# The first attention on two 64-row tiles of the array: seven products instead of nine, value products in halves, the first unit projected directly, and no loops

## The chip, the cores and the metric

The kernel runs on one core of one Trainium2 chip. The metric is the device time of one execution in microseconds (us), as the median over several executions. A core has TensorE (PE in the profile, with its weight loads as PEld), VectorE (DVE), ScalarE (ACT), GpSimd (POOL) and SyncE (SP), which here only issues DMAs. They run side by side and meet at semaphores.

## The reference

Two transformer layers on 2 sequences of 1024 tokens with 128 features. The change is in the first attention alone:

```python
q = (x @ Wq.T).reshape(B, S, 16, 8).transpose(0, 2, 1, 3)   # 16 heads of 8 features
k = x @ Wk.T                                                 # one key and one value for all heads
v = x @ Wv.T
dist = softmax(einsum('bhqd,bkd->bhqk', q, k) / sqrt(8))
att  = einsum('bhqk,bkd->bhqd', dist, v)
x = x + att                                                  # x before: layernorm(x)
```

Behind it come a mixture of 8 experts, a second attention (16 heads, Taylor features, causal) and a feed-forward layer, all in float32 accuracy.

## The kernel before

The 2048 tokens are 4 chunks of 512. Four heads of one chunk make a **unit**: 16 units, 4 for each chunk, and a unit has 8 key tiles of 128 keys (`kt`).

To get float32 accuracy from bfloat16 matmuls, a query and a key value are split in three bfloat16 parts (high, middle, low), and 9 products of parts are stacked along the contraction: 8 features times 9 products are 72 rows, three more rows hold the negated maximum of each query, and the stack is padded with zeros to 96 rows (`STACK`). So each matmul of scores (line 373) or for a maximum (line 360) has 96 rows of contraction and takes the whole array of 128 rows. The stacked queries lie in `arena`; DMAs put them there (`copies`, lines 718 to 723: nine of 128 KB for a chunk, one for each product, each into 8 partitions), after GpSimd has zeroed rows 64 to 95 (`zeros`).

Each unit runs this pipeline:

- **Maxima.** For each query tile and head (16 items a unit) two matmuls against all 1024 keys fill a pair of PSUM banks; VectorE reduces 128x1024 to 128x1 (line 594). Two pairs of banks take turns.
- **Negated maxima.** VectorE negates, GpSimd makes three bfloat16 parts, TensorE transposes them (line 390), ScalarE copies them to `neg_t` (line 526), and one DMA puts them into the stack (line 727). The scores of a unit wait for it.
- **Scores and exponentials.** For each key tile four matmuls (one a head, line 373) into two PSUM banks in turn, and four exponentials of 128x512 on ScalarE (line 519). A score matmul waits for the exponential two before it, since they share a bank.
- **Values.** For each key tile four matmuls in four 32-column tiles of the array (line 380), float32, 512 columns each. In the trace each is two MATMUL records.
- **Result.** ScalarE copies the sums out (line 532), TensorE transposes them (line 404), VectorE divides and adds to `x` (lines 608 to 614).

The order on each engine is written out by hand: TensorE's in `unit`, which takes the maxima of the coming unit (from its item `EARLY` = 4 on) between the score matmuls. Most units run in hardware loops (`Fori`), so that one piece of code serves many units. Before the first unit come the layer norm of all four chunks, the projections, the splits and the copies.

Of the kernel before, what the change touches and what calls it, by code (L numbers as in the profile page):

```python
# [22 lines left out]
P = 128  # L23
# [14 lines left out]
UNITS = CHUNKS * GROUPS  # L38
STACK = 96
SCALE0 = float(1.0 / np.sqrt(DH0))  # L40

PRODUCTS0 = [(n // 3, n % 3) for n in range(9)]
MROW = DH0 * len(PRODUCTS0)

# [137 lines left out]
def build(nc, x_in, wq0, wk0, wv0, marks0, rw, rb, gate_w, up_w, down_w, wqk1, wv1, wo1, g1, wg2, wu2, wd2, out):  # L182
    ctx = ExitStack()
    with ctx:
# [3 lines left out]
        def sem(name):  # L188
# [7 lines left out]
            "parts": sb("parts", [P, 4, 3, CH], BF16),  # L196
# [9 lines left out]

        arena = sb("arena", [STACK, UNITS * HG * CH], BF16)

# [33 lines left out]
        def router_products(pe, tiles):  # L242
# [3 lines left out]
            for t in tiles:  # L246
# [4 lines left out]
        first_attention(nc, ctx, sb_first, sem, b, norms, norm_banks, banks, pair_banks, arena, split,  # L251
                        router_products, w_up, s_exp_w, s_gu, probs, work, ident16,
                        s_x, s_w0, x_dram, wq0, wk0, wv0, marks0,
# [9 lines left out]

        y_sb = sb("y_sb", [P, PAIRS + 1, SEQ])
# [7 lines left out]
def first_attention(nc, ctx, sb, sem, b, norms, norm_banks, banks, pair_banks, arena, split_ops, router_products, w_up,  # L272
                    s_exp_w, s_gu, probs, work, ident16,
                    s_x, s_w0, x_dram, wq0, wk0, wv0, marks0, later_loads):

    x, xnT, ident = b["x"], b["xnT"], b["ident"]

    q_op = arena[:, :].rearrange("r (u h n) -> r u h n", u=UNITS, h=HG)
    q_rows = arena[:, :].rearrange("r (c m) -> r c m", c=CHUNKS)
    k_op = sb("k_op", [STACK, TOKENS], BF16)  # L280
    v_op = sb("v_op", [P, TILES, 32])
    wq_sb, wk_sb, wv_sb = sb("wq0_sb", [P, P]), sb("wk0_sb", [P, STACK]), sb("wv0_sb", [P, DH0])


    k_marks = sb("k_marks", [STACK, 3])
    q_parts = b["parts"]
    k_high, k_middle = (sb(f"k_{n}", [STACK, CH], BF16) for n in ("high", "middle"))
    q_rest = work[:, 0:CH]
    k_rest = work[0:STACK, CH:2 * CH]
    tops = sb("tops", [P, UNITS, TPC, HG])  # L290
    zero = sb("zero", [P, TPC, HG])
    neg, neg_rest = sb("neg", [P, TPC, HG]), sb("neg_rest", [P, TPC, HG])
    neg_parts = sb("neg_parts", [P, TPC, 3, HG], BF16)
    neg_t = sb("neg_t", [3 * HG, CH], BF16)
# [5 lines left out]
    s_zeroed, s_const = sem("s_zeroed"), sem("s_const")  # L300
    s_qproj, s_qhi, s_qrest, s_qmid, s_qlo = (sem(f"s_q_{n}") for n in ("proj", "hi", "rest", "mid", "lo"))
    s_kproj, s_khi, s_krest, s_kmid, s_k = (sem(f"s_k_{n}") for n in ("proj", "hi", "rest", "mid", "op"))
    s_copied = [sem("s_copied0"), sem("s_copied1")]
    COPIES = 16 * len(PRODUCTS0)
    s_vproj, s_v = sem("s_vproj"), sem("s_v")

    s_mx, s_red = sem("s_mx"), sem("s_red")  # L310
    s_neg, s_nhi, s_nrest, s_nmid, s_nparts = (sem(f"s_n_{n}") for n in ("neg", "hi", "rest", "mid", "parts"))
# [4 lines left out]


    with nc.Block() as block:
        MAXES = TPC * HG


        PROJECT_K, PROJECT_Q = 3, 6


        NORM_TURNS, NORM_RSTDS = (3, 4, 6), (1, 2, 5)
        K_HIGH, Q_HIGH, K_MIDDLE = 5, 9, 11
        EARLY = 4
        EXPS = HG * KT

        def score_bank(u, h):  # L330

            if isinstance(u, int) and u == UNITS - 1 and h >= 2:
                return pair_banks[h - 2][:, 1, :]
            return banks[h % 2][:, :]

        @block.tensor
        def _(pe):
            def project_k(c):

                pe.wait_ge(norm.done, c + 1)  # L340
                if c:
                    pe.wait_ge(s_krest, c)
                nc.tensor.matmul(banks[3][0:STACK, :], wk_sb[:], xnT[:, CH * c:CH * (c + 1)],
                                 start=True, stop=True).then_inc(s_kproj, 1)

            def project_q_v(c):
                if c:
                    pe.wait_ge(s_qrest, c)
                nc.tensor.matmul(banks[2][:, :], wq_sb[:], xnT[:, CH * c:CH * (c + 1)], start=True, stop=True).then_inc(s_qproj, 1)
                for k in range(TPC):  # L350
                    mm = nc.tensor.matmul(banks[c % 2][:, DH0 * k:DH0 * (k + 1)],
                                          xnT[:, CH * c + P * k:CH * c + P * (k + 1)], wv_sb[:], start=True, stop=True)
                mm.then_inc(s_vproj, 1)

            def maximum(u, i, half, bt):

                t, h = i // HG, i % HG
                if half == 0 and not (isinstance(u, int) and u == 0 and i < 2):
                    pe.wait_ge(s_red, u * MAXES + i - 1)
                mm = nc.tensor.matmul(pair_banks[i % 2][:, half, :], q_op[:, u, h, P * t:P * (t + 1)],  # L360
                                      k_op[:, bt * SEQ + half * CH:bt * SEQ + (half + 1) * CH], start=True, stop=True)
                if half:
                    mm.then_inc(s_mx, 1)

            def scores(u, kt, h, bt):

                if isinstance(u, int) and u == UNITS - 1 and (kt or h >= 2):
# [3 lines left out]
                elif not (isinstance(u, int) and u == 0 and kt == 0 and h < 2):  # L371
                    pe.wait_ge(s_exp, u * EXPS + HG * kt + h - 1)
# [34 lines left out]
            def unit(u, bt, bt_1, bt_2, first=False):  # L407

                u_is_last = isinstance(u, int) and u == UNITS - 1
                if u_is_last:  # L410
                    pe.wait_ge(s_red, UNITS * MAXES)
# [1102 lines left out]
```

## Time and profile before

| | before |
|---|---|
| median of 3 runs | 1083.3 us (1082.77 to 1083.42) |
| the profiled execution | 1080.62 us |
| its span, first to last instruction | 1078.6 us |
| busy in the span: PE, DVE, ACT, POOL | 975.4, 666.3, 596.6, 93.8 us |
| granted TensorE clock, mean | 0.941 |

The table of busy times is an average over stages with different limits. The first attention takes about the first 487 us of the span; the experts, the second attention and the feed-forward layer follow. A clock of 1.0 is 2.4 GHz, 0.5 is 1.2 GHz.

### The profile page before, as it was taken

To read this page: it belongs to the slowest core of one execution; us is meant where nothing else is said; L and a number is where in the kernel's file an instruction comes from. 1 tells how busy PE (TensorE), PEld (TensorE's weight loads), DVE (VectorE), ACT (ScalarE), POOL (GpSimd) and SP (SyncE) were. 2 spreads that over 40 slices of the span, in tenths; PEclk is the share of its full clock that TensorE was granted. 3 is DMA by queue.
4 is the path that set the end of the run, shared out by engine and by line. 5 is a ranking of instruction groups with operands and counts; after the bars stand their busy time and mean duration, and the time that the engine had idled before them with its cause. 6 is when DMAs were issued, how large, how long until landed. Compare 5 with 4: busy or idle time off the path is not lost. (4 is left out here: it accounts for less than half of the span.)

```text
span 1078.6 us, 17107 instructions
## 1 busy us (share of the span) xinstructions
PE 975.4 (90%) x5144; PEld 434.2 (40%) x5144; DVE 666.3 (62%) x1146; ACT 596.6 (55%) x1016; POOL 93.8 (9%) x147
## 2 busy tenths in 40 slices
PE   3459999999999999978999995799899899989998
PEld 2202222222222222226888882233233363333386
DVE  6467787777878778665655573355456456545533
ACT  3116777777777777773222233467567527656631
POOL 5100000000000000030131302000000000000000
PEclk9658999999999999988999995799899899989999
DMA  2553000000000000012010107523242222400001
GB/s 57 61 65 38 1 0 0 0 1 2 1 1 0 1 0 1 2 30 67 16 29 15 29 1 87 65 32 45 33 49 32 32 32 33 55 7 0 0 1 40
DMA packets 31412, 25.91 MB, mean 24 GB/s; under 512 B 3536, under 2 KB 31120, under 8 KB 31376
## 3 DMA queue, kind: packets, MB, share of 16 engines
q1 hardware_dynamic: 31376, 25.44, 16.2%
q8 instruction: 22, 0.36, 0.1%
q14 instruction: 14, 0.11, 0.1%
HBM read 6.88 MB, written 1.05 MB: 7 GB/s over the span
## 5 line engine op out<-in xcount | busy, mean ns | idle before, releaser
L594 DVE TENSOR_REDUCE tops<-pair 128x1024 f32 (+1 forms) x256 | 303.8, 1220 | 80.5 <-PE pair L360 79.6
L519 ACT ACTIVATE probs<-bank 128x512 f32<-128x512 f32 x496 | 277.0, 596 | 101.3 <-PE bank L373 96.3
L1225 ACT ACTIVATE probs<-pair 128x1024 f32<-128x1024 f32 x192 | 151.2, 812 | 107.3 <-PE pair L1105 106.8
L373 PE MATMUL bank<-arena,k_op 96*128 (+1 forms) x496 | 191.5, 390 | 12.5 <-DMA arena<-neg_t 6.8
L360 PE MATMUL pair<-k_op,arena 96*128 96x512 bf16 x512 | 179.7, 397 | 20.2 <-DVE tops L594 10.4
L1121 PE MATMUL bank<-probs,v_sb 128*64 128x512 f32 (+3 forms) x768 | 169.5, 522 | 0.0
L380 PE MATMUL bank<-probs,v_op 128*32 128x512 f32 x1024 | 138.2, 612 | 3.6 <-ACT probs L519 2.4
L373 PEld LDWEIGHTS bank<-arena,k_op 96*128 96x128 bf16 x496 | 48.1, 97 | 193.0 <-ACT probs L519 144.2
L1317 DVE TENSOR_SCALAR probs<-probs 128x1024 f32<-128x1024 f32 (+3 forms) x160 | 86.4, 540 | 39.3 <-ACT probs L1225 37.7
L1105 PE MATMUL pair<-arena 96*128 (+4 forms) x384 | 98.6, 340 | 6.9 <-DMA arena<-parts 6.4
L798 PE MATMUL pair<-x_parts,w_parts 128*128 128x512 f32 x384 | 98.8, 407 | 4.1 <-DVE work L881 2.5
L853 ACT ACTIVATE work<-pair 128x512 f32<-128x512 f32 x64 | 38.1, 598 | 104.9 <-PE pair L798 104.9
L1312 DVE SCALAR_TENSOR_TENSOR probs<-probs,w_down 128x256 f32<-128x256 f32 x128 | 53.9, 421 | 60.2 <-ACT probs L1225 58.1
L798 PEld LDWEIGHTS pair<-x_parts,w_parts 128*128 128x128 f32 x384 | 71.2, 192 | 18.6 <-DVE work L881 2.9
L360 PEld LDWEIGHTS pair<-k_op,arena 96*128 (+1 forms) x512 | 45.6, 100 | 63.9 <-DVE tops L594 22.4
L881 DVE TENSOR_TENSOR work<-work,pair 128x512 f32<-128x512 f32 x64 | 43.6, 685 | 41.3 <-ACT work L853 41.3
L1105 PEld LDWEIGHTS pair<-arena 96*128 (+1 forms) x384 | 29.2, 100 | 97.5 <-issue 82.3
L1121 PEld LDWEIGHTS bank<-probs,v_sb 128*64 128x64 f32 x768 | 38.9, 137 | 63.8 <-issue 45.5
L809 PEld LDWEIGHTS bank<-w_down,work 128*128 128x128 f32 x512 | 62.1, 192 | 2.8 <-issue 0.4
L809 PE MATMUL bank<-w_down,work 128*128 128x128 f32 x512 | 62.3, 275 | 0.0
L1094 PE MATMUL bank<-wv_sb,xnT 128*128 (+1 forms) x256 | 41.8, 312 | 19.3 <-DMA arena<-parts 18.0
L1094 PEld LDWEIGHTS bank<-wv_sb,xnT 128*128 128x128 f32 x256 | 35.5, 214 | 38.7 <-issue 32.0
(139 smaller groups left out, 743.4 us busy)
## 6 DMA issues: line engine op xcount, KB each, us to landing
arena<-parts SPq DMA_DIRECT2D x132, 128.0 KB, 4.6
x<-x_in SPq DMA_DIRECT2D x4, 256.0 KB, 3.2
w_up<-gate_w SPq DMA_DIRECT2D x8, 128.0 KB, 2.0
w_up<-up_w SPq DMA_DIRECT2D x8, 128.0 KB, 2.2
w_down<-down_w SPq DMA_DIRECT2D x8, 128.0 KB, 2.2
out<-x SPq DMA_DIRECT2D x4, 256.0 KB, 2.3
w_down<-wqk SPq DMA_DIRECT2D x12, 64.0 KB, 4.6
wv_sb<-wv SPq DMA_DIRECT2D x1, 512.0 KB, 3.9
```

The costliest lines, as they stand in the source:

```text
L360: mm = nc.tensor.matmul(pair_banks[i % 2][:, half, :], q_op[:, u, h, P * t:P * (t + 1)], k_op[:, bt * SEQ + half * CH:bt * SEQ + (half + 1 ...
L373: nc.tensor.matmul(score_bank(u, h), k_op[:, bt * SEQ + P * kt:bt * SEQ + P * (kt + 1)], q_op[:, u, h, :], start=True, stop=True).then_inc ...
L380: mm = nc.tensor.matmul(banks[2][32 * h:32 * h + 32, :], v_op[:, bt * KT + kt, :], probs[:, 2 * (kt % 2) + h // 2, h % 2, :], start=(kt == ...
L519: nc.scalar.activation(probs[:, 2 * (kt % 2) + h // 2, h % 2, :], score_bank(u, h), ACT.Exp, scale=SCALE0).then_inc(s_exp, 1)
L594: nc.vector.tensor_reduce(tops[:, u, i // HG, i % HG:i % HG + 1], pair_banks[i % 2][:, :, :], axis=AX.XY, op=ALU.max).then_inc(s_red, 1)
L798: mm = nc.tensor.matmul(pair_banks[f][:, m, :], split.w[:, slot, wp, DFF0 * m + P * f:DFF0 * m + P * (f + 1)], split.x[:, xp, CH * c:CH * ...
L809: mm = nc.tensor.matmul(banks[c % 2][:, P * t:P * (t + 1)], hidden[:, c % 2, f, P * t:P * (t + 1)], w_down[:, slot, f, :], start=(f == 0), ...
L1094: mm = nc.tensor.matmul(banks[2][:, P * k:P * (k + 1)], xnT[:, col:col + P], wv_sb[:, bass.ds((g - PAIRS * bt) * P, P)], start=True, stop= ...
L1105: mm = nc.tensor.matmul(pair_banks[i % 2][:, h, q0:CH], qk_op[:, 1, head, P * kt:P * (kt + 1)], qk_op[:, 0, head, CH * c + q0:CH * (c + 1) ...
L1121: mm = nc.tensor.matmul(banks[c][DV1 * h:DV1 * (h + 1), q0:CH], v_sb[:, kt, DV1 * h:DV1 * (h + 1)], probs[:, i % 4, h, q0:CH], start=(kt = ...
L1225: nc.scalar.activation(probs[:, i % 4, :, q0:CH], pair_banks[i % 2][:, :, q0:CH], ACT.Square, bias=1.0, scale=0.25).then_inc(s_square, 1)
L1317: mm = nc.vector.tensor_scalar(tile[:, :, q0:CH], tile[:, :, q0:CH], 1.0, None, ALU.add)
```

## The change

1. **Seven products and two row tiles.** The products (2, 1) and (2, 2) are dropped. 8 times 7 are 56 rows; with the three rows of the negated maximum a head needs 59 rows (`KROWS`), so two heads of a unit stand above each other, one in rows 0 to 58 and one in rows 64 to 122 (`ROWS` = 64, `row_tile`). Heads 0 and 1 take the lower 64 rows, heads 2 and 3 the upper. A score matmul and a maximum matmul use 64 rows each, and their order is such that each score matmul is followed by a maximum matmul of the other half of the rows (`ITEM_HEADS`). The keys are stacked in both halves.
2. **Values in blocks of 256 columns.** The four value matmuls of a key tile become four of 256 columns after the second score matmul and four after the fourth.
3. **First unit projected directly.** Its stacked queries are computed by two matmuls with stacked weights (`wq0_first`) and split on the spot into `q_first`, as the keys are, without a DMA.
4. **Copies in lots.** A chunk now needs 14 copies of 64 KB. Chunk 0's are issued half by SP and half by ACT; those of chunks 1, 2 and 3 in two lots in units 1 and 2, 4 and 5, 8 and 9. The zeroing is gone. The negated maxima go by two DMAs a unit in place of one.
5. **Later preparation.** The norm of chunks 2 and 3, the projections of keys, values and queries of the later chunks move into units 0 to 7 (`MIDDLE`), at key tiles 3 to 6. `EARLY` is 8.
6. **Unrolled.** All 16 units are written out on all engines. The negation moves from VectorE into GpSimd's first step. The loads for the experts are issued in unit 12.

```diff
+HEAD_TILES = 2
+ROWS, SLOTS = P // HEAD_TILES, HG // HEAD_TILES
-PRODUCTS0 = [(n // 3, n % 3) for n in range(9)]
+PRODUCTS0 = [(0, 0), (0, 1), (1, 0), (0, 2), (2, 0), (1, 1), (1, 2)]
 MROW = DH0 * len(PRODUCTS0)
+KROWS = MROW + MARKS
...
+    EARLY = 8
+    FIRST_HEADS = (0, 2, 1, 3)
+    ITEM_HEADS = (2, 0, 3, 1)
+    NORM_UNIT = {0: 2, 1: 3}
+    MIDDLE = {0: ("query", 1), 1: ("turn", 2), 2: ("turn", 3), 3: ("query", 2), 4: ("key", 2), 5: ("key", 3),
+              6: ("value", 1), 7: ("query", 3)}
+    COPY_UNIT = {1: 1, 4: 2, 8: 3}
...
-                nc.tensor.matmul(score_bank(u, h), k_op[:, bt * SEQ + P * kt:bt * SEQ + P * (kt + 1)],
-                                 q_op[:, u, h, :], start=True, stop=True).then_inc(s_sc, 1)
+                nc.tensor.matmul(score_bank(u, h), k_op[row_tile(h, KROWS), key:key + P], query_rows(u, h, KROWS),
+                                 start=True, stop=True).then_inc(s_sc, 1)
...
+                cols = slice(HALF_CH * half, HALF_CH * (half + 1))
                 for h in range(HG):
-                    mm = nc.tensor.matmul(banks[2][32 * h:32 * h + 32, :], v_op[:, bt * KT + kt, :],
-                                          probs[:, 2 * (kt % 2) + h // 2, h % 2, :], start=(kt == 0), stop=(kt == KT - 1))
+                    mm = nc.tensor.matmul(banks[2][32 * h:32 * h + 32, cols], v_op[:, tile, :],
+                                          probs[:, 2 * (kt % 2) + h // 2, h % 2, cols],
+                                          start=(kt == 0 and half == 0), stop=(kt == KT - 1 and half == 1))
...
                 for kt in range(KT):
                     if kt == 0:
-                        pe.wait_ge(s_ndma, 16 * (u + 1))
+                        pe.wait_ge(s_ndma, NDMA * (u + 1))
+                    scores(u, kt, 0)
+                    part_of_maximum(kt, 0)
+                    scores(u, kt, 1)
+                    part_of_maximum(kt, 1)
+                    part_of_values(kt, 0)
+                    scores(u, kt, 2)
+                    part_of_maximum(kt, 2)
+                    scores(u, kt, 3)
+                    part_of_maximum(kt, 3)
+                    part_of_values(kt, 1)
+                    if kt == 1 and u:
+                        outputs(u - 1)
+                    if kt == 3 and u in MIDDLE:
+                        perform(MIDDLE[u])
+                    if kt == 5 and not last:
+                        if u in MIDDLE:
+                            consumed(MIDDLE[u])
+                        negated(u + 1)
...
+            project_k(0, banks[3])
+            project_first(0, banks[2])
+            project_k(1, banks[0])
+            project_first(1, banks[1])
+            pe.wait_ge(s_frest, 1)
+            project_q(0, banks[2])
+            pe.wait_ge(s_frest, 2)
+            project_v(0, banks[1])
+            for n in range(MAXES + 2):
+                for half in range(2):
+                    maximum(n, half)
+            negated(0)
+            for n in range(MAXES + 2, MAXES + EARLY):
+                for half in range(2):
+                    maximum(n, half)
+            for u in range(UNITS):
+                unit(u)
...
             def rows(u):
                 sp.wait_ge(s_ncopied, u + 1)
-                sp.dma_start(q_op[MROW:MROW + 3, u, :, :], neg_t[:, :]).then_inc(s_ndma, 16)
+                for r in range(HEAD_TILES):
+                    first, each = ROWS * r + MROW, MARKS * SLOTS
+                    target = q_first[first:first + MARKS, :, :] if u == 0 else q_op[first:first + MARKS, u, :, :]
+                    sp.dma_start(target, neg_t[each * r:each * (r + 1), :]).then_inc(s_ndma, 16)
```

On TensorE, one key tile of a unit, in the kernel before (L373 scores, L360 maxima, L380 values):

```order
L373 MATMUL bank<-arena,k_op 128x512
L360 MATMUL pair<-k_op,arena 128x512 x2
L373 MATMUL bank<-arena,k_op 128x512
L380 MATMUL bank<-probs,v_op 32x512 x4
L373 MATMUL bank<-arena,k_op 128x512
L360 MATMUL pair<-k_op,arena 128x512
L373 MATMUL bank<-arena,k_op 128x512
L360 MATMUL pair<-k_op,arena 128x512
```

And now (L403 scores, L389 maxima, L412 values):

```order
L403 MATMUL bank<-q_op,k_op 128x512
L389 MATMUL pair<-k_op,q_op 128x512
L403 MATMUL bank<-q_op,k_op 128x512
L389 MATMUL pair<-k_op,q_op 128x512
L412 MATMUL bank<-probs,v_op 32x256 x4
L403 MATMUL bank<-q_op,k_op 128x512
L389 MATMUL pair<-k_op,q_op 128x512
L403 MATMUL bank<-q_op,k_op 128x512
L389 MATMUL pair<-k_op,q_op 128x512
L412 MATMUL bank<-probs,v_op 32x256 x4
```

Scores and maxima now alternate strictly, and the values stand in two groups of half the columns.

On SP, from the first copies to the second unit's rows, in the kernel before (L723 copies of the queries, L727 negated maxima; `arena` is the stack):

```order
L723 DMA arena<-parts 8x16x512 [waits s_q_lo,s_zeroed]
L723 DMA arena<-parts 8x16x512 x8
L723 DMA arena<-parts 8x16x512 [waits s_q_lo,s_zeroed]
L723 DMA arena<-parts 8x16x512 x8
L723 DMA arena<-parts 8x16x512 [waits s_q_lo,s_zeroed]
L723 DMA arena<-parts 8x16x512 x8
L727 DMA arena<-neg_t 3x4x512 [waits s_ncopied]
```

And now (L815 copies, L823 negated maxima; `q_first` and `q_op` are the stacks):

```order
L815 DMA q_op<-q_parts 8x8x512 [waits s_q_lo]
L815 DMA q_op<-q_parts 8x8x512 x6
L823 DMA q_first<-neg_t 3x2x512 [waits s_ncopied]
L823 DMA q_first<-neg_t 3x2x512
L823 DMA q_op<-neg_t 3x2x512 [waits s_ncopied]
L823 DMA q_op<-neg_t 3x2x512
L815 DMA q_op<-q_parts 8x8x512 [waits s_q_lo]
L815 DMA q_op<-q_parts 8x8x512 x7
```

The copies of three chunks no longer stand ahead of the first negated maxima, and each unit's negated maxima are two DMAs.

## Rows read from the trace of the kernel before

**Rows 1.** Busy us (instructions) of each engine in 26 us of steady units, then clock, DMA.

```profile
core 0: us, PE busy (x) PEld busy (x) DVE busy (x) ACT busy (x) POOL busy (x), PEclk, DMA share, GB/s
189.00:215.00 26.00, 25.45 (x144) 7.11 (x143) 20.75 (x22) 19.30 (x36) 0.88 (x4) 1.00 0.00 0
```

**Rows 2.** Timeline of PE, one key tile: start, length, engine, what, count.

```profile
210.03 0.39 PE L373 MATMUL bank<-arena,k_op 96*128 x1
210.25 0.59 PE L360 MATMUL pair<-k_op,arena 96*128 96x512 bf16 x2
210.69 0.38 PE L373 MATMUL bank<-arena,k_op 96*128 x1
211.00 1.06 PE L380 MATMUL bank<-probs,v_op 128*32 128x512 f32 x8
212.00 0.39 PE L373 MATMUL bank<-arena,k_op 96*128 x1
...
213.08 0.39 PE L373 MATMUL bank<-arena,k_op 96*128 x1
```

**Rows 3.** Timeline of ACT and of DVE beside it; in brackets the idle time before.

```profile
212.43 2.32 ACT L519 ACTIVATE probs<-bank 128x512 f32<-128x512 f32 x4 [0.50 <-PE bank L373]
...
218.67 3.48 DVE L594 TENSOR_REDUCE tops<-pair 128x1024 f32 x3
```

**Rows 4.** Groups by line, 111 to 423 us: count, busy us, mean ns, idle before.

```profile
L404 PE MATMUL bank<-ident,work 128*128 128x128 f32 x52 | 7.8, 272 | 0.0
L532 ACT ACTIVATE work<-bank 128x512 f32<-128x512 f32 x12 | 7.3, 605 | 0.0
L526 ACT ACTIVATE neg_t<-bank 12x512 bf16<-12x512 bf16 x12 | 7.0, 586 | 0.0
L390 PE MATMUL bank<-ident,neg_parts 128*12 128x128 bf16 x48 | 4.7, 220 | 0.0
```

**Rows 5.** Timeline of the start, up to the first scores.

```profile
2.52 10.73 POOL L673 MEMSET arena<- 32x4096 f32 x3
...
5.60 4.20 DVE L91 TENSOR_SCALAR xn<-x,mv,rstd 128x128 f32<-128x128 f32 x4 [0.78 <-ACT rstd L104]
...
14.29 1.91 PE L343 MATMUL bank<-xnT,wk_sb 128*96 128x512 f32 x2
...
17.05 0.74 DVE L572 SCALAR_TENSOR_TENSOR work<-k_high,k_marks,bank 96x512 f32<-96x512 bf16 x1 [3.15 <-ACT k_high L498]
...
20.52 40.96 SPq L723 DMA_DIRECT2D arena<-parts  x27
...
21.09 1.11 DVE L91 TENSOR_SCALAR xn<-x,mv,rstd 128x128 f32<-128x128 f32 x4 [0.66 <-DVE mv L81]
...
43.65 0.60 ACT L502 ACTIVATE parts<-bank 128x512 bf16<-128x512 f32 x1 [10.93 <-DMA arena<-parts]
...
61.69 0.60 ACT L502 ACTIVATE parts<-bank 128x512 bf16<-128x512 f32 x1 [11.41 <-DMA arena<-parts]
...
65.85 5.92 DVE L594 TENSOR_REDUCE tops<-pair 128x1 f32<-128x1024 f32 x5
...
78.85 0.61 PE L373 MATMUL bank<-arena,k_op 96*128 96x512 bf16 x1 [3.01 <-DMA arena<-neg_t]
```

**Rows 6.** The DMAs of line 727: count, ns min/median/max, first and last start.

```profile
L727 SPq DMA_DIRECT2D arena<-neg_t x15: 739/751/802, 104.0 to 455.1; - x15
```

**Rows 7.** Timeline at the start of the last unit: SP's issue, the scores it releases.

```profile
455.13 0.75 SPq L727 DMA_DIRECT2D arena<-neg_t  x1
...
457.39 0.59 PE L373 MATMUL bank<-arena,k_op 96*128 96x512 bf16 x2 [0.86 <-DMA arena<-neg_t]
```

**Rows 8.** Timeline of the last unit: a norm on ScalarE, a normalisation, the last values.

```profile
463.36 0.30 ACT L102 ACTIVATE logv<-mv,eps 128x4 f32<-128x4 f32 x1
...
464.00 4.42 DVE L91 TENSOR_SCALAR xn<-x,mv,rstd 128x128 f32<-128x128 f32 x4 [10.15 <-ACT rstd L104]
...
484.49 1.06 PE L380 MATMUL bank<-probs,v_op 128*32 128x512 f32 x8 [0.96 <-ACT probs L519]
```

More of the change, by code:

```diff
@@ L355, in maximum, with project_first @@
[L355 to L361, printed above, removed]
+            def project_first(s, bank):
+                nc.tensor.matmul(bank[:, :], wq_first[:, s, :], xnT[:, 0:CH], start=True, stop=True).then_inc(s_fproj, 1)
@@ new lines, in project_q, with project_v @@
+            def project_q(c, bank):
+                pe.wait_ge(norm.done, c + 1)
+                nc.tensor.matmul(bank[:, :], wq_sb[:], xnT[:, CH * c:CH * (c + 1)],
+                                 start=True, stop=True).then_inc(s_qproj, 1)
+            def project_v(bt, bank):
+                pe.wait_ge(norm.done, 2 * bt + 2)
+                for k in range(KT):
+                    t = KT * bt + k
+                    mm = nc.tensor.matmul(bank[:, DH0 * k:DH0 * (k + 1)], xnT[:, P * t:P * (t + 1)], wv_sb[:], start=True, stop=True)
+                mm.then_inc(s_vproj, 1)
@@ L492, in _, with high_k @@
         def _(act):
-            def split(c):
+            def high_k(c, bank):
                 act.wait_ge(s_kproj, c + 1)
@@ L529, in result, with perform @@
                 act.wait_ge(s_pv, KT * (u + 1))
-                if not (isinstance(u, int) and u == 0):
+                if u:
                     act.wait_ge(s_ot, u)
                 nc.scalar.activation(pv_sb, banks[2][:, :], ACT.Copy).then_inc(s_pvcopy, 1)
-            def unit(u, first=False, last=False):
+            def perform(task):
+                name, n = task
+                if name == "query":
+                    high_q(n, banks[3])
+                elif name == "turn":
+                    norm.scalar_copy(act, n, [banks[3], banks[3]])
+                elif name == "key":
+                    high_k(n, banks[3])
+                else:
+                    copy_v(n, banks[3])
@@ L535, in unit, with perform_second @@
+            def perform_second(task):
+                name, n = task
+                if name == "query":
+                    middle_q(n)
+                elif name == "key":
+                    middle_k(n)
+            def unit(u):
+                last = u == UNITS - 1
                 for kt in range(KT):
                     exponentials(u, kt)
-                    if kt == 0 and not first:
+                    if kt == 0 and u:
                         result(u - 1)
+                    if kt == 2 and u in NORM_UNIT:
+                        norm.scalar_rstd(act, NORM_UNIT[u])
+                    if kt == 4 and u in MIDDLE:
+                        perform(MIDDLE[u])
```

531 lines of the change are left out of this document (282 added, 249 removed).

## The prediction

> **What bounds the kernel now.** I read the busy time by stretches first, then the timeline of one steady unit, then the start and the last unit. Outside the first attention nothing changes but addresses, so the sum is over the first 485 us.
>
> In steady units TensorE is busy 25.45 of 26 us at full clock, VectorE 20.75 and ScalarE 19.30 [rows 1]. Units follow each other every (455.1 - 104.0)/14 = 25.08 us [rows 6]. Within a unit a key tile lasts 213.08 - 210.03 = 3.05 us [rows 2]. What sets it is a ring between TensorE and ScalarE, with TensorE's own work in it. The reader can take five lengths from the rows:
> - one bfloat16 matmul of 512 columns holds the array 0.22 us (210.03 to 210.25) [rows 2];
> - the values start 0.31 after the last score, so 0.09 more than a matmul, and the next score starts 1.00 after them [rows 2];
> - a score's exponential starts 0.43 after the score (212.00 to 212.43) [rows 2, 3];
> - the next score into that bank starts 0.65 after that exponential started (212.43 to 213.08) [rows 2, 3];
> - four exponentials take 2.32, so 0.58 each [rows 3].
>
> The check: the third score starts 1.97 after the first, behind two maxima, a score and the whole value group, and the next tile's first score 0.43 + 0.65 later, 3.05 in all. ScalarE would need only 4 x 0.58 = 2.32. A reduction costs about 1.14 when they follow closely (3.48 for three, the last one's 1.22 included) [rows 3], two in a key tile 2.3. So TensorE is the bound, with VectorE and ScalarE close below.
>
> **The change, part by part.**
>
> *The key tile.* If a score matmul and the maximum matmul behind it run in the two halves of the array at once, the pair holds it 0.22 and not 0.44. Nothing in the trace shows two row tiles together. What it shows is four column tiles together: eight value records done in 1.06, where one after the other they would take at least 8 x 0.22 = 1.76 [rows 2]. The bounds are 0.22 and 0.44 a pair (somewhat more in a rival below); I take 0.22, since the nearest row, of tiles in the other direction, shows complete overlap.
>
> The value group in halves: a bfloat16 record is listed 0.38 long for 0.22 of the array, so 0.16 of the 1.06 is the way through; 0.90 goes with the columns and 0.10 is left until the next score at 1.00. Half the columns cost 0.45 + 0.10 = 0.55, and 0.09 ahead. The bounds are 0.50 (all of it with the columns) and 1.00 (none, which would make the total 1085; but 0.90 of it follows the columns by the row).
>
> Now the ring for half a key tile of length H. From the second score to the third: 0.22 + 0.09 + 0.55 = 0.86. Call the distance of the first two scores a; then H = a + 0.86. The first exponential starts at 0.43, the second at 0.43 + 0.58 = 1.01, and the fourth score 0.65 behind it, at a + H = 1.66. Hence H = (1.66 + 0.86)/2 = 1.26, and a key tile 2.52. Eight make 20.2 against 24.4.
>
> *What else a unit holds.* Before, it came to 25.08 - 24.4 = 0.7, since ScalarE had 0.7 of slack in each tile. Now it has 0.2. Two copies of 0.6 on ScalarE [rows 4] cost 0.5 each. TensorE's transposes of the result and of the negated maxima, 0.15 and 0.10 each, four of both [rows 4], are half hidden in a (0.40, where 0.22 is needed): 0.5. VectorE's division and addition delay the next maximum: 0.3. The negated maxima: let the last exponential of key tile 6 start at T. The copy ends at T + 1.18. From SP's issue to the scores it takes 2.26 and an issue 0.75 [rows 7], the second DMA is one issue later: T + 4.3. By the ring the next unit's first score could start at T + 3.3: 1.0 of waiting, where 0.86 is seen in this row. Sum 2.8, a unit 23.0. All that queues behind this wait on TensorE is the whole unit.
>
> *Work moved into units 0 to 7.* Each projection of 512 columns takes 0.9 at full clock (1.91 for its two records at half clock) [rows 5] and one or two ScalarE passes of 0.6, and in three query and two key units TensorE also waits, at the end of key tile 5, for VectorE's split, which stands behind a reduction: 2 us each, 10 in all; the two turns and the values 1 each; the first unit at low clock and with a norm 2. Together 15.
>
> *Fifteen units:* 15 x 23.0 + 15 = 360 against 457.39 - 78.85 = 378.5 [rows 5, 7]: **-18.5**.
>
> *The start.* Scores begin at 78.85 now [rows 5]. Before them stand two waits for the copies: the first lot lands at 43.65, the second at 61.69, 18.0 apart for 9 x 128 KB, 64 KB a us [rows 5]. The changed kernel needs no copy for unit 0. Normalisation: 5.60 plus 1.3 for chunk 1's statistics put ahead; then twice 1.1 and not 4.2, since the 4.2 stands beside GpSimd's zeroing (2.52 to 13.25) and 1.11 is seen without it [rows 5]. So it ends near 9, first projection about 9.5 to 11.4 at low clock, then eight links on VectorE of 0.74 [rows 5] that take turns with ScalarE: operands at 17.5 to 18.5, first reduction 19.3. The next unit's maxima need chunk 0's copies: their last part is ready about 23.2, and 14 x 64 KB take 14/18 of the 23.1 that the first lot took for 18 x 64 KB (20.52 to 43.65) [rows 5], 18 us, and land at 41. The 16 reductions of unit 0 are done at 19.3 + 0.7 + 16 x 1.17 (5.92 for five) [rows 5] = 38.7, so VectorE waits some 2 us. TensorE then has maxima up to item 23 before the first score: 41 + 6 x 1.17 + 1.3 = 49.5. **-29.3**, bounds -24 (the lot takes the first lot's whole 23.1 us) and -32 (no wait for copies at all).
>
> *The last unit*, 457.4 to 485.5. VectorE's normalisation takes 4.42, not 1.11, while GpSimd splits weights beside it [rows 5, 8]; TensorE's turns and then ScalarE wait for it. With the loads issued in unit 12 GpSimd is mostly done before. The ring without maxima lies between ScalarE's 2.32 and 2.52, say 2.45; eight tiles, three norms of 0.5 (their first half is 0.30) [rows 8] and four copies of 0.6 [rows 4] are 23.5 against 28.1, **-4.6**. The bounds are 0 and -6.
>
> *At nothing:* loops (the counters' work lies in TensorE's queue ahead of its matmuls), the negation on GpSimd (0.2 each way, beside reductions), `one` and the moved buffers; without cover some 0.2 a unit.
>
> *Sum:* 1080.6 - 18.5 - 29.3 - 4.6 = 1028.2 for an execution like the profiled one. That one is 2.7 below the median of its runs, so **1031**.
>
> **Two rules weighed.** The trace shows overlap of column tiles only [rows 2]. The Trainium skill, TensorE: Matmul & The Clock Gate, Part 3, reports 3.07x for four row tiles, so 77% of the ideal. By it a pair would cost an estimated 0.29, H 1.30, and the total about 8 us more; no row here shows it. The first lot of copies is issued from two engines. The rate of 64 KB a us is the rows' for one [rows 5]. By the Trainium skill, DMA: Bandwidth & Descriptors, Issuing engines are not separate DMA queues, a second issuer saves only issue time, so the lot would land at the same 41; were the rate doubled, the start would gain 3 us more. No run here shows two issuers.
>
> **Rivals.**
> - *The row tiles don't overlap.* For it: no row shows such a pair. A half tile is then 4 x 0.22 + 0.09 + 0.55 = 1.52 at the least, a key tile 3.04, eight of them 24.3; of the 2.8 about 1.0 goes, since ScalarE then has time for its two copies: 26.1 a unit. 15 x 3.1 = 46 more: **1077**.
> - *ScalarE becomes the bound.* If switching between scores and values is partly hidden, H falls to 1.16: 18.6 + 1.2 + 1.0 for the DMA wait = 20.8 a unit, 15 x 2.2 = 33 less: **998**. Against it: 0.09 and 0.10 to 0.14 stand around every value group in the rows.
> - *Slower: each change of the row half empties the array,* as a change to values does (0.09 + 0.10 at least) [rows 2]. There are six such changes in a key tile, 6 x 8 x 15 = 720 in all; with 0.19 each 137 us over the first rival: **1214**. It decides from (1083 - 1077)/720, some 9 ns a change. Against it: four column tiles follow each other within the value group without a gap.
>
> **How the numbers follow.** Forecast 0.63 (its own range 1012 to 1052), no overlap 0.16, ScalarE bound 0.13, drain 0.08. The range 1000 to 1078 leaves out the drain, half of the ScalarE case and some of the first rival's upper side. A difference under 0.2%, about 2 us, can't be told from none. Faster: 0.63 + 0.13 + 0.13 = 0.89; same 0.03 (the first rival's upper edge); slower 0.08.
>
> **What would show it.** Right: starts of a score and of the maximum behind it within a few hundredths; key tiles of 2.5; first scores near 49; units of 23 with a wait of about 1 for the negated maxima, which takes the place of TensorE's work as the largest loss; query and key units near 25. Wrong: starts 0.22 apart (first rival), ScalarE without idle time (second), gaps between matmuls of one kind (third), or a half value group of 0.8 or more, which would cost 2 us a unit.

## The result and the profile after

The changed kernel takes **998.06** us (median of four runs, 997.43 to 1002.02) against 1083.31, a ratio of 0.9222 (95% interval 0.9197 to 0.9246). The prediction of 1031 was too slow by 33 and its range, which began at 1000, missed. Some executions of a kernel fall in a slower state and are left out of the medians here and below. The profiled execution took 997.43, its span 995.6. These are its busy times, TensorE's clock, and the groups of the first attention (lines 389 and 403 are the maxima and scores, 412 the values, 694 the reductions, 580 the exponentials):

```profile
PE 920.0 (92%) x6172; PEld 422.6 (42%) x6172; DVE 655.3 (66%) x1134; ACT 587.4 (59%) x1018; POOL 81.0 (8%) x143
...
PEclk8589999999999999799999958998998999999999
...
L694 DVE TENSOR_REDUCE tops<-pair 128x1 f32<-128x1024 f32 x256 | 304.8, 1220 | 34.2 <-PE pair L389 28.0
L580 ACT ACTIVATE probs<-bank 128x512 f32<-128x512 f32 x496 | 268.6, 594 | 67.3 <-PE bank L403 63.4
...
L403 PE MATMUL bank<-q_op,k_op 59*128 59x512 bf16 x464 | 160.7, 386 | 12.6 <-DMA q_op<-neg_t 7.3
L389 PE MATMUL pair<-k_op,q_op 56*128 56x512 bf16 x480 | 167.4, 395 | 3.5 <-DMA q_op<-q_parts 1.4
```

VectorE and ScalarE have the reductions and exponentials they had before, and idle less before them: 34.2 and 67.3, where the kernel before has 80.5 and 101.3:

```profile
L594 DVE TENSOR_REDUCE tops<-pair 128x1024 f32 (+1 forms) x256 | 303.8, 1220 | 80.5 <-PE pair L360 79.6
L519 ACT ACTIVATE probs<-bank 128x512 f32<-128x512 f32 x496 | 277.0, 596 | 101.3 <-PE bank L373 96.3
```

The span is 83.0 shorter, and the sum can be read from three marks of each trace, the first score, the start of the last value matmul of the first attention, and the end:

| profiled execution | first score | last value matmul | from there to the end |
|---|---|---|---|
| before | 78.85 | 485.0 | 593.6 |
| after | 48.46 | 407.0 | 588.6 |
| difference | -30.4 | -47.6 between the two | -5.0 |

**The start.** The timeline of the changed kernel answers to [rows 5]:

```profile
6.26 2.11 DVE L97 TENSOR_SCALAR xn<-x,mv,rstd 128x128 f32<-128x128 f32 x8
...
19.20 1.23 DVE L694 TENSOR_REDUCE tops<-pair 128x1 f32<-128x1024 f32 x1 [1.25 <-PE pair L389]
...
23.02 5.01 SPq L815 DMA_DIRECT2D q_op<-q_parts  x7
23.02 5.39 ACTq L653 DMA_DIRECT2D q_op<-q_parts  x7
...
39.25 1.11 PE L389 MATMUL pair<-k_op,q_op 56*128 56x512 bf16 x4 [1.45 <-DMA q_op<-q_parts]
...
48.46 0.63 PE L403 MATMUL bank<-q_first,k_op 59*128 59x512 bf16 x1
```

Eight normalisations take 2.11 (forecast twice 1.1), the first reduction stands at 19.20 (19.3), the lot of copies is issued at 23.02 (23.2) and lets TensorE go on at 39.25 (41), and the first score is at 48.46 (49.5).

**A key tile.** The timeline of one of unit 9, with nothing beside the attention's own work in it, answers to [rows 2, 3]. Columns: start, busy, engine, line, operation:

```profile
293.00 0.39 PE L403 MATMUL bank<-q_op,k_op 59*128 59x512 bf16 x1
293.01 0.39 PE L389 MATMUL pair<-k_op,q_op 56*128 56x512 bf16 x1
293.23 0.39 PE L403 MATMUL bank<-q_op,k_op 59*128 59x512 bf16 x1
293.24 0.39 PE L389 MATMUL pair<-k_op,q_op 56*128 56x512 bf16 x1
293.43 2.21 ACT L580 ACTIVATE probs<-bank 128x512 f32<-128x512 f32 x4 [0.25 <-PE bank L403]
293.55 0.64 PE L412 MATMUL bank<-probs,v_op 128*32 128x256 f32 x8
294.12 0.39 PE L403 MATMUL bank<-q_op,k_op 59*128 59x512 bf16 x1
294.18 0.37 PE L389 MATMUL pair<-k_op,q_op 56*128 56x512 bf16 x1
294.57 0.39 PE L403 MATMUL bank<-q_op,k_op 59*128 59x512 bf16 x1
...
294.89 0.64 PE L412 MATMUL bank<-probs,v_op 128*32 128x256 f32 x8
295.46 0.39 PE L403 MATMUL bank<-q_op,k_op 59*128 59x512 bf16 x1
```

A score and the maximum behind it start 0.01 apart (0.06 at 294.12), and the next pair 0.23 later: the two row tiles run at once. Half a value group takes 0.57 from its start to the next score. The key tile is 295.46 - 293.00 = 2.46, where it was 3.05. ScalarE's four exponentials span 2.21, though they hold a wait for the third score (0.04). The first two of the four, listed one by one:

```profile
293.43 0.60 ACT L580 ACTIVATE probs<-bank 128x512 f32<-128x512 f32 x1 [0.25 <-PE bank L403]
293.92 0.59 ACT L580 ACTIVATE probs<-bank 128x512 f32<-128x512 f32 x1
```

They start 0.49 apart, though the first is listed as 0.60 long. This distance from start to start is called the **pitch** below.

Units 8 to 14 last 21.69 on average from first score to first score (25.1 before). Eight tiles of 2.45 are 19.6; the other 2.09 are, in the unit from 298.77 on, key tile 1 (3.25, the result's copy and transposes), 4 (2.65, VectorE's division and addition), 5 (2.66, the transposes of the negated maxima) and 7 (3.31, the wait for their DMA). The last of these is this row of the same timeline:

```profile
298.77 0.39 PE L403 MATMUL bank<-q_op,k_op 59*128 59x512 bf16 x1 [0.71 <-DMA q_op<-neg_t]
```

### The profile page after: what moved, and what is told of

Same layout as the page of the kernel before. It is cut to its first block and busy times, and to the rows that moved or that the text cites. A ratio compares the mean times of both kernels' runs of the same rounds, so it can differ in the third digit from the quotient of the medians.

```text
span 995.6 us, 17695 instructions
## 1 busy us (share of the span) xinstructions
PE 920.0 (92%) x6172; PEld 422.6 (42%) x6172; DVE 655.3 (66%) x1134; ACT 587.4 (59%) x1018; POOL 81.0 (8%) x143
## 5 line engine op out<-in xcount | busy, mean ns | idle before, releaser
L694 DVE TENSOR_REDUCE tops<-pair 128x1 f32<-128x1024 f32 x256 | 304.8, 1220 | 34.2 <-PE pair L389 28.0
L580 ACT ACTIVATE probs<-bank 128x512 f32<-128x512 f32 x496 | 268.6, 594 | 67.3 <-PE bank L403 63.4
L403 PE MATMUL bank<-q_op,k_op 59*128 59x512 bf16 x464 | 160.7, 386 | 12.6 <-DMA q_op<-neg_t 7.3
L389 PE MATMUL pair<-k_op,q_op 56*128 56x512 bf16 x480 | 167.4, 395 | 3.5 <-DMA q_op<-q_parts 1.4
L412 PE MATMUL bank<-probs,v_op 128*32 128x256 f32 x2048 | 164.9, 394 | 2.2 <-ACT probs L580 0.4
L403 PEld LDWEIGHTS bank<-q_op,k_op 59*128 59x128 bf16 x464 | 39.9, 93 | 143.1 <-ACT probs L580 113.1
L412 PEld LDWEIGHTS bank<-probs,v_op 128*32 128x32 f32 x2048 | 40.5, 108 | 78.3 <-issue 65.7
```

The source lines that it names most:

```text
L389: mm = nc.tensor.matmul(pair_banks[n % 2][:, half, :], query_rows(u, h, MROW)[:, P * t:P * (t + 1)], k_op[row_tile(h, MROW), first_key:fir ...
L403: nc.tensor.matmul(score_bank(u, h), k_op[row_tile(h, KROWS), key:key + P], query_rows(u, h, KROWS), start=True, stop=True).then_inc(s_sc, 1)
L412: mm = nc.tensor.matmul(banks[2][32 * h:32 * h + 32, cols], v_op[:, tile, :], probs[:, 2 * (kt % 2) + h // 2, h % 2, cols], start=(kt == 0 ...
L580: nc.scalar.activation(probs[:, 2 * (kt % 2) + h // 2, h % 2, :], score_bank(u, h), ACT.Exp, scale=SCALE0 / COPIES0).then_inc(s_exp, 1)
L694: nc.vector.tensor_reduce(tops[:, u, t, h:h + 1], pair_banks[n % 2][:, :, :], axis=AX.XY, op=ALU.max).then_inc(s_red, 1)
```

## The experiments

Times are medians against the kernel before on the same chip, which gave 1082.5, 1083.7 and 1083.1 in the three sets. In brackets stand the ratio to it and its 95% interval.

**1. Both heads of a pair in one row half.** Score and maximum then can't overlap; nothing else changes.

```diff
-    ITEM_HEADS = (2, 0, 3, 1)
+    ITEM_HEADS = (0, 2, 1, 3)
```

> The changed kernel with one order changed: each maximum matmul uses the same 64 rows as the score matmul ahead of it, so that no two neighbours can run at once. Theory (the overlap of the two row halves carries the gain of the steady units): half a key tile is 4 x 0.22 + 0.09 + 0.57 = 1.54, a key tile 3.08 and not 2.45, a unit near 25.9 and not 21.7, the total near 1060. Rival (the gain comes from the shorter stack, the missing loops or the split values, and the pairs matter little): total within 10 us of 998.

Measured: 1316.9, and 1342.2 in a second execution (run 2's expectation quotes their mean), far above both expectations. Windows of its trace, with TensorE's busy time first and the granted clock ahead of the last two numbers:

```profile
95.00:140.00 45.00, 45.00 (x193) 11.24 (x192) 21.31 (x30) 19.87 (x36) 1.04 (x4) 0.50 0.05 9
255.00:285.00 30.00, 29.95 (x234) 9.17 (x226) 23.97 (x24) 21.86 (x42) 0.95 (x4) 1.00 0.08 12
```

In both stretches TensorE is idle for 0.05 us at most. From 255 on its clock is 2.4 GHz, a score and a maximum start 0.22 apart and key tiles are 3.08, as the theory said; the two units that lie wholly at this clock, 4 and 5, take 26.7, with key projections in them. From 95 on it is granted 1.2 GHz, key tiles are 5.65 and units 47.7. So pairs in one half don't overlap, as the theory had it, but this run can't price the overlap, since the clock is mixed in.

**2. The same, over all 128 rows.** This tells whether the clock goes with the rows that a matmul fills.

```diff
-    k_op[row_tile(h, KROWS), key:key + P], query_rows(u, h, KROWS)
+    k_op[:, key:key + P], full_rows(u, h)
```

(the maxima alike; `full_rows` is the same operand without its row slice. GpSimd first zeroes two blocks of the query stack, so that no row is unset. Both halves of the rows are now multiplied into one result, so the first attention's values are not the reference's.)

> The previous experiment with both heads of a pair in the same row half (1329.5) held TensorE at 0.50 of its clock for most of the first attention, though it was busy there all the time, while the kernel before, with the same order of one matmul after the other, but 96 rows, ran at full clock. Here each score and maximum of that experiment is taken over all 128 rows instead of 56 or 59, and GpSimd first sets two blocks of the query operand to zero so that no row is unset; the values of the first attention are then not the reference's (both halves are multiplied into one result). Number and length of the matmuls stay. Theory A, the clock goes with how much of the array a matmul fills: full clock from some point in unit 0 or 1 on, key tiles of 3.08 as in the full-clock stretch of that experiment (units of 26.6), first scores some 10 to 25 late because of the zeroing (two writes of 16384 elements on GpSimd), total 1070 to 1090. Theory B, the clock goes with something else in the changed order (no pause at all on TensorE): half clock again, units of 46.7, total 1320 to 1360.

Measured: 1071.4, one execution, on another chip than run 1. Same matmuls in number, columns and order, TensorE busy 29.42 of 30 where run 1 had 29.95, and the clock is whole here and from 72 to the end of the attention:

```profile
255.00:285.00 30.00, 29.42 (x231) 9.61 (x234) 23.41 (x24) 22.25 (x43) 2.10 (x5) 1.00 0.07 12
```

This is what theory A expected and not theory B. It doesn't show that the rows alone decide: run 1 itself had the whole clock from 215 to 297 with 56 and 59 rows. This run also prices the overlap. Its first score is at 70.45 (the zeroing) and its last value matmul at 478.0, so 407.6 between them, against 358.5 in the changed kernel: **the overlap is worth 49**, more than the 47.6 by which the stretch fell. Without it the value groups in halves, the moved work and the rest leave the stretch where it was (406.2 in the kernel before).

**3. Value groups whole again.**

```diff
-  part_of_values(kt, 0)   # after the second score
-  part_of_values(kt, 1)   # after the fourth
+  part_of_values(kt)      # after the second score, 512 columns
```

> The changed kernel with the value matmuls in one group of 512 columns after the second score, as before. Theory (ring of TensorE and ScalarE, pitch of exponentials 0.48): from the second score to the third 0.31 + 1.00 = 1.31; from there to the next tile's second score 0.43 + 0.48 + 0.66 = 1.57; a key tile 2.88, less what a unit's other work hides in it: total near 1038. With the pitch of 0.58 that the prediction took, the key tile would be 2.98. Rival (TensorE's sum of work decides, and the group's form matters little: 1.75 for four pairs and one group of 1.09 against 2.45 now): total within 10 us of 998.

Measured: 1021.4 (ratio 0.9442, 0.9392 to 0.9493). The ring's 2.88 is there to the hundredth, in this timeline:

```profile
299.94 0.39 PE L403 MATMUL bank<-q_op,k_op 59*128 59x512 bf16 x1
...
302.82 0.39 PE L403 MATMUL bank<-q_op,k_op 59*128 59x512 bf16 x1
```

But a steady unit is 23.71 to 23.76, so 0.7 over eight such tiles and not 2.1: a key tile is 0.43 longer than in the changed kernel with the same work on ScalarE, and the two copies hide in that. The halves are worth 23, not 40. Forecasting side work at a fixed price beside a ring whose slack had changed was wrong here.

**4. The negated maxima's copy between two exponentials.**

```diff
             for h in range(HG):
+                if kt == 6 and h == 2 and u < UNITS - 1:
+                    negated(u + 1)
...
-                        negated(u + 1)   # after the fourth
```

> The changed kernel with ScalarE's copy of the negated maxima between the second and third exponential of key tile 6, 1.1 us earlier. Theory (every unit waits about 0.96 for the negated maxima's second DMA): the wait goes, 15 x 0.9 = 13 us less, total near 985. Rival (the copy now delays the third exponential and with it the ring, by 0.3 to 0.5 a unit): 5 to 9 us less. Second rival (something else is late right behind it): no difference.

Measured: 993.1 (0.9179, 0.9143 to 0.9214). The last value matmul stands at 398.0, 9.0 earlier. Timeline around the next unit's first score, at 292.10:

```profile
288.46 0.57 ACT L589 ACTIVATE neg_t<-bank 12x512 bf16<-12x512 bf16 x1
...
289.56 0.39 PE L403 MATMUL bank<-q_op,k_op 59*128 59x512 bf16 x1
...
292.10 0.37 PE L403 MATMUL bank<-q_op,k_op 59*128 59x512 bf16 x1
```

Key tile 7 is 2.54 and not 3.31, and key tile 6 2.49 and not 2.45. The wait for the DMA is gone, and the copy costs 0.04 where it stands now. A unit is 0.65 shorter, not 0.87 as the theory had it, since key tile 1 rose from 3.25 to 3.36. The total alone, 5.0 below 998.1, would fit the first rival (5 to 9); the last value matmul and the two key tiles tell them apart.

**5. The kernel before, its loops written out** (`for u in range(...)` in place of each counted loop, on every engine).

> The kernel before with its hardware loops of the first attention written out, nothing else. Theory (loops cost nothing, as predicted): within 3 us of 1083. Rival (the missing loops are a part of the unforecast 31 us): 8 to 15 us less, units of 24.1 to 24.5 in place of 25.1.

Measured: 1078.6 over ten runs (0.9960, 0.9938 to 0.9981). Its units are 24.87, 0.23 shorter, the last value matmul comes at 481.3. So some 4 us (2 to 7 by the interval), between the two expectations. The forecast put the loops at nothing.

**6. The changed kernel again.**

> The changed kernel once more, unaltered, so that the next experiment is compared with it on one chip. Expected 998, within 996 to 1002. From the last value group of the first attention to the end its profiled execution took 588.6, where five other kernels with the same code there took 591.0 to 596.1. Theory A, these differ by chance from execution to execution: a profile here shows 589 to 596 there, and its start, units and last unit within 1 of 48.5, 336.9 and 21.9. Theory B, the change makes the rest shorter: 588 to 589 again.

Measured: 998.6 over five runs (997.0 to 1002.4). The last value matmul is at 406.6, but the rest takes 591.9. Over the twelve profiles of the changed kernel and its variants the rest ran from 588.5 to 593.5, with the same code; the kernel before and run 5 took 593.6 and 596.1. In the five executions, a granted clock of 0.951 to 0.953 goes with 997.0 to 998.6, and 0.945 to 0.946 with 1000.3 and 1002.4. That is theory A: the -5.0 of the table above is no more than the spread between executions. But both profiles of the kernel before lie above all twelve others, so that the change makes the rest a few us shorter is not ruled out.

**7. TensorE's side work in the gap ahead of the fourth score,** together with the edit of run 4.

```diff
                     part_of_maximum(kt, 2)
+                    if u and kt in (1, 2):
+                        outputs(u - 1, range(2 * kt - 2, 2 * kt))
+                    if kt in (3, 4) and u in SPLIT_UNITS:
+                        perform_part(MIDDLE[u], kt - 3)
+                    if kt == 5 and not last and u not in MIDDLE:
+                        negated(u + 1)
                     scores(u, kt, 3)
```

> The changed kernel with the copy of the negated maxima between the second and third exponential of key tile 6 (as in the experiment that came to 993.1), and TensorE's side work moved to where it waits in a key tile: between the third score with its maximum and the fourth score it stands idle some 0.24 (third score at 1.11, fourth at 1.56 of 2.45). The result's four transposes go there two in key tile 1 and two in key tile 2, the negated maxima's four there in key tile 5 of units 8 to 14, and the query, key and value projections in two halves in key tiles 3 and 4. Ring theory: key tile 1 loses 0.4 of its 0.8 to 0.9, key tile 5 its 0.2, the projections some 0.4 each: 15 x 0.4 + 7 x 0.2 + 6 x 0.4 = 10 less than with the copy alone, about 983. Rival, VectorE becomes the bound (two reductions take 2.3 to 2.36 of the 2.45): the gaps close only in part, 988 to 993. Rival 2, TensorE is the bound without idle time and moving the work brings nothing: 993.

Measured: 990.0 (0.9131, 0.9111 to 0.9151), which looks like a gain over run 4 and mostly isn't: the last value matmul is at 399.2, 1.2 later than there, where the ring theory expected some 10 less. Against run 4, key tile 1 fell from 3.36 to 3.06, but key tile 2 rose from 2.45 to 2.74 and key tile 5 from 2.66 to 2.85. Two transposes put the fourth score 0.70 behind the third where 0.46 had to pass anyway, so the gap hides little. Whether VectorE also holds the tile, as the first rival had it, this run does not separate. One part did gain: unit 6, whose value projection in one piece (1.95) is followed by a drop to half clock in the changed kernel and in run 4, took 22.54 at full clock where run 4 has 23.84.

**8. One issuer for the first lot** (SP issues all fourteen copies).

> The changed kernel with chunk 0's fourteen copies all issued by SP, and none by ScalarE. In the changed kernel they are issued from two engines from 23.0 on and the next unit's maxima start at 39.25. Theory A, the transfers are the bound (14/18 of the 23.1 that the kernel before took for eighteen copies of 64 KB from SP alone, 18.0): maxima at 41, total 0 to 2 more than the changed kernel, and what is seen is that two issuers gave 1.8 at most. Theory B, they are bound by issue on each queue, two engines halve it: maxima near 47 to 50, total about 8 to 10 more. Theory C, as the first, but ScalarE's seven issues (5.4) held up nothing and SP alone is as fast: no change, 39 to 39.5.

Measured: 999.7 (0.9226, 0.9196 to 0.9257), no difference to the 998.6 of run 6. Timeline:

```profile
22.89 9.85 SPq L810 DMA_DIRECT2D q_op<-q_parts  x14
...
37.93 2.16 PE L389 MATMUL pair<-k_op,q_op 56*128 56x512 bf16 x4 [0.26 <-DMA q_op<-q_parts]
```

Issued from one engine the lot lets TensorE go at 37.93, issued from two at 39.25 and 39.10: fourteen copies in 15.0 and in 16.2. The second issuer gives nothing. None of the three theories had one issuer land 1.2 earlier.

**9 and 10. One small instruction more on ScalarE,** behind the first or behind the second exponential of each key tile.

```diff
                                          scale=SCALE0 / COPIES0).then_inc(s_exp, 1)
+                    if h == 0 and 0 < u < UNITS - 1:      # run 10: h == 1
+                        nc.scalar.activation(tiny[:, 0:1], marks[:, 0:1], ACT.Copy)
```

> The changed kernel with one small instruction more on ScalarE (a copy of one value per partition, estimated at 0.2 from the 0.205 of a 128x4 one) behind the first exponential of each key tile of units 1 to 14, so between the first and the second. Ring theory: the fourth score waits for the bank that the second exponential frees, so whatever stands between the first two exponentials lengthens the key tile by its whole length: 14 x 8 x 0.2 = 22 more, steady key tiles 2.65, total about 1020. Rival, TensorE or VectorE is the bound and ScalarE only follows: fewer than 8 us more, key tiles 2.45 to 2.5.

> The same small instruction behind the second exponential instead, where ScalarE waits some 0.15 for the third score (second exponential at 0.91 and 0.48 long in its pitch, third score at 1.11 and its exponential 0.43 later). Ring theory: the third exponential is late by 0.05, the next key tile's first score waits for it until 1.59 + 0.66 = 2.25 and stands at 2.45 anyway: hidden, 0 to 5 more than 998, key tiles 2.45 to 2.5. Rival, ScalarE is the bound throughout: as in the experiment before, about 22 more.

Measured: 1004.1 and 998.8. The first one's timeline:

```profile
297.77 0.60 ACT L581 ACTIVATE probs<-bank 128x512 f32<-128x512 f32 x1 [0.34 <-PE bank L404]
...
298.26 0.19 ACT L584 ACTIVATE tiny<-marks_sb 128x1 f32<-128x1 f32 x1
298.36 1.66 ACT L581 ACTIVATE probs<-bank 128x512 f32<-128x512 f32 x3
```

The small copy is listed 0.19 long and pushes the next exponential back by only about 0.10: the second starts 0.59 after the first, where 0.49 is usual (the expectations took 0.48). The total, 6 more and not 22, would fit the rival's "fewer than 8", but its key tiles of 2.45 to 2.5 did not come. With 0.10 the ring theory holds tile by tile: the fourth score comes at 1.65 and not 1.57, and ordinary key tiles last 2.54 to 2.55 and not 2.45. The two tiles that wait for something else (4 and 7) hide it, so a unit gains 0.41, and the last value matmul comes 6.2 later. Behind the second exponential the same instruction costs nothing (406.7, units 21.68). So ScalarE as a whole is not the bound; the distance between its first and second exponential is a link of the ring. My 22 took the listed length for the pitch, the same slip as in the prediction.

**11. Unit 0's maxima held until the copies land.**

```diff
                         pe.wait_ge(s_first, h % SLOTS + 1)
+                        pe.wait_ge(s_copied[0], COPIES)
```

(and on VectorE the split that the copies depend on stands ahead of the first reduction.)

> The changed kernel with the maxima of unit 0 held until chunk 0's copies have landed, which they don't read: what the direct projection of the first unit is worth. In the changed kernel these maxima start at 18.4 and the copies land at 39.1. (The split of the query's projection on VectorE now stands ahead of the first reduction, 1.2 earlier, since the copies depend on it.) If the reductions from the start on are the chain to the first score, all 24 come later: first maximum at 38 to 39, first score 20 later at 67 to 68, total 1016 to 1018. Rival: TensorE and VectorE would have waited for the copies anyway at unit 1's maxima and only part of it shows: 8 to 12 more.

Measured: 1015.8. Its first maximum starts at 36.15 and its first score at 65.24, 16.8 later than in the changed kernel: the chain theory, less the 3 by which the lot landed earlier. Projecting the first unit directly is worth **at least 17 of the start's 30**. What else changed there, one lot of copies in place of two and no zeroing beside the normalisation among it, is the remainder; no run splits that.

**12. Three edits together:** those of 4 and 8, and unit 6's value projection in halves as in 7.

> The changed kernel with three small edits that the profiles point to: the copy of the negated maxima between two exponentials (last value group 9.0 earlier), all copies of chunk 0 issued by SP (unit 1's maxima 1.2 earlier), and in unit 6 the value projection's eight matmuls in two halves where TensorE waits, in key tiles 3 and 4 (unit 6 took 22.5 in place of 23.8 and kept full clock). Expected: last value group of the first attention at 396 against 406.6 to 407.0, so 10.5 less than the changed kernel, 988 (986 to 991, as the rest takes 589 to 593.5 from execution to execution). Rival: the gains overlap at the start and unit 0 gives the 1.2 back, as the run with one issuer ended its attention at 407.0 as before: 397.5 and 989 to 992.

Measured: **988.6** over five runs (986.8 to 991.0), ratio 0.9139 (0.9120 to 0.9158), the last value matmul at 395.9 and the first score at 47.45. Some 9.5 less than the changed kernel, as expected (396 and 988). Its median is the lowest here; run 7's 990.0 lies within its interval, though its last value matmul comes 3.3 later.

## Why the prediction missed

The ring of TensorE and ScalarE does set the key tile, but the prediction took a wrong length into it and overpriced what stands beside it. The terms, all off on the same side (the last unit runs to the end of its last values, so the rest is 593.1 before and 588.3 after):

| term | forecast | measured | faster by |
|---|---|---|---|
| first score | 49.5 | 48.46 | 1.0 |
| eight key tiles, times 15 | 20.2 each unit | 19.6 | 9.0 |
| what else a unit holds, times 15 | 2.8 | 2.09 | 10.7 |
| work moved into units 0 to 7 | 15 | 11.5 | 3.5 |
| last unit | 23.5 | 21.9 | 1.6 |
| rest of the kernel | 0 | -4.8 | 4.8 |
| profiled run to median | 2.7 | 0.6 | 2.1 |

The sum is 32.7 of the 32.9 between 1031 and 998.1. No single term would have missed the range; that all erred on one side did it.

- **The step that failed first is "four exponentials take 2.32, so 0.58 each".** The 2.32 [rows 3] was a listed group of four that held a pause for a score. Two that follow without one start 0.49 apart with 0.60 listed for the first, so the pitch is **0.49**. With it the fourth score stands at 0.43 + 0.49 + 0.65 = 1.57 and the next tile's first 0.31 + 0.57 behind, 2.45, which is what the trace has; run 9 lengthened just this pitch and saw the tile follow, and run 10 put the same instruction behind it for nothing. The trace of before had it too, in two rows of the group of four in [rows 3]:

```profile
212.43 0.60 ACT L519 ACTIVATE probs<-bank 128x512 f32<-128x512 f32 x1 [0.50 <-PE bank L373]
212.92 0.59 ACT L519 ACTIVATE probs<-bank 128x512 f32<-128x512 f32 x1
```

  The Trainium skill (ScalarE: Activation LUTs, What ACT_TABLE_LOAD costs) states that consecutive activations overlap by about 93 ns; the trace agrees within 0.02 (0.60 - 0.49 = 0.11), and the prediction had not weighed that sentence.
- **"Two copies cost 0.5 each ... 1.0 of waiting" counted the negated maxima's copy twice.** It stands ahead of the DMA on one chain, so its time is part of the wait. Key tile 7 is 0.86 over an ordinary one, not 1.5. Moving that copy (run 4) left 0.09 of it.
- **Moved work.** The "2 each" of the query and key units was high: units 1 to 5 and 7 cost 0.6 to 1.2 over a steady one. What was costly is unit 0 (2.7, at half clock up to some 56; forecast 2) and unit 6 (2.7, where half clock followed the small matmuls; forecast 1), and neither price was from a row.
- **The last unit** lost its slow normalisation as said (1.11, not 4.42 [rows 8], with GpSimd's splitting over by 387.6), but its tiles were taken at 2.45: those without other work last 2.19 to 2.21, below the 2.32 that ScalarE was said to need. That is the wrong length of the exponentials again.
- **"Loops at nothing"** was off by some 4 in the kernel before (run 5): 0.23 a unit, close to the 0.2 that the prediction gave for the case without cover.
- **The rest of the kernel** was left at 0. Run 6 showed that -4.8 lies within the spread between executions, which the range should have held; a small gain in it is not ruled out.
- **Row tiles overlap,** as chosen: 0.00 to 0.06 between a score and its maximum in the key tile shown. By the Trainium skill's figure for four row tiles (TensorE: Matmul & The Clock Gate, Part 3) a pair would have cost an estimated 0.29; the trace has 0.22 to 0.23, and the measurement decides. The rival without overlap was priced well, at 46 against the 49 of run 2.
- **The rival that ScalarE becomes the bound gave 998** and did not come: its half tile of 1.16 would be 2.32 a tile, its unit 20.8, where 2.45 and 21.69 are measured, and run 10 put an instruction on ScalarE for nothing. That it named the measured total is luck: the start, the moved work, the last unit and the rest, which it left as forecast, made up for it.
- **The drain at each change of the row half** did not come: no gap stands between matmuls of one kind.
- **The second issuer:** the rule of the Trainium skill that was weighed (DMA: Bandwidth & Descriptors, Issuing engines are not separate DMA queues) has a second issuer save issue time only. Run 8 agrees: two gave no earlier landing than one, 16.2 against 15.0. The rate was off: 64 KB each 1.07 to 1.16, not 1.28.

## What to carry to other kernels

In a ring between two engines, take the pitch of back-to-back instructions (start to start, where no wait stands between them), never the listed length and never a group's total that may hold a wait. A side instruction's price depends on the place in the ring, so charge it by the chain it stands on, once: the same copy cost 0.86 at the end of key tile 6, with the wait that it caused, and 0.04 in its tile between the second and third exponential. And compare small edits by marks inside the trace (here the last value matmul) as well as by the total, since some 590 us of the same code behind it vary by up to 5 between the profiles of the changed kernel and its variants.

## What the runs showed of the hardware

- **TensorE without any idle time was granted half its clock for long stretches.** In run 1, with matmuls of 56 to 59 rows in one 64-row tile at a time, it was at 1.2 GHz ahead of the first score already and up to 214, and again from 297 to 723, busy 100.00 us of each 100 from 299 to 699. Of the timeline of run 1, what stood just ahead of the rise and of the fall:

```profile
212.47 2.08 PE L367 MATMUL bank<-xnT,wq_sb 128*128 128x512 f32 x2
...
293.48 1.95 PE L374 MATMUL bank<-wv_sb,xnT 128*128 128x8 f32 x16
```

  A projection over 128 rows ends at the rise (the same projection at 68.33 brought none), and sixteen small matmuls of the value projection stand ahead of the fall; ahead of the dip in the changed kernel's unit 6 stands the same group. The same columns over 128 rows (run 2) and two 64-row tiles at once (the changed kernel) ran at 2.4 GHz. A unit took 47.7 at the one level and 26.7 at the other. What exactly decides was not separated further.
- Two 64-row tiles overlap wholly: 0.22 to 0.23 for both, as 0.22 for one.
- Fourteen 64 KB copies landed in 15.0 when SP issued them alone, and in 16.2 with ScalarE issuing half.
